# Adaptive-norm block with a routed feed-forward: group 0's rows, routing layout and the last weighted sum rearranged

## Chip, cores and metric
One core of a Trainium2 chip runs the whole block in one launch. The metric is the device time of one execution in microseconds (us). The engines are TensorE (PE, its weight loads PEld), VectorE (DVE), ScalarE (ACT), GpSimd (POOL) and SyncE (SP), which here only issues DMAs. "Idle before" is the time an engine stood still ahead of an instruction.

## What is computed
x is 4 sequences of 1024 tokens of 256 features. Everything is f32.

```
mod = silu(c) @ wmod                  # six rows of 256 per sequence: sa, ca, ga, sb, cb, gb (ga, gb at least 0.25 in size)
h = layernorm(x) * (1 + ca) + sa
x = x + ga * attention(h)             # two running sums over time with rotors exp(i t f) and exp(i 10 h Wk), then @ Wo
h = layernorm(x) * (1 + cb) + sb      # 4096 tokens
logits = h @ router_w                 # 16 experts
w, idx = top_k(softmax(logits), 2)    # equal logits: the lower expert first
rank = how many earlier tokens chose this expert in the same choice; kept if rank < 640
y = sum over the two kept choices of w * down(silu(gate(h)) * up(h)), by the expert chosen
x = x + gb * y
```

## The kernel before
**Attention.** The sequences are cut in windows of 512 tokens, 8 groups in all (g), and the 1024 channels in 8 blocks of 128 (cb). One unit u is one block of one group: 64 units, u = 8 g + cb. In the loop over units, VectorE does `turns(u + 1)`, then the products, running sums and probe of unit u (L1133, L1141, L1142, L1156, L1165, L1177). GpSimd makes the odd products (L1483), the position heads (L1491), starts a DMA that adds one tile to the other, and adds the parts to `mixed` (L1505). TensorE computes keys for u + 1 (L599) and values (L608), one user of the shared bank, and the output projection of unit u - 4 (`project_out`, L526) into two banks that collect a group. With the eighth unit of a group goes a correction (L523, weights `fix`). `fix` is made in units 10 and 11 and copied by ScalarE (L829).

**Rows of a group.** When group g - 1's projection is complete, in unit cb = 3 of group g, VectorE runs `read_heads` (L1105 x4 scales the banks, L1109 x4 adds the input rows). After that ScalarE sums (cb = 3), squares (cb = 4) and shifts the rows (cb = 5), GpSimd makes the factor (`rstd`, cb = 4), TensorE transposes them (cb = 7). SyncE waits for `x2_done`, stores the rows, loads those of g + 2 and, after `h2n_done`, the input rows of g. `project_out` of the group's first unit waits for `x2_done`, as it overwrites the banks.

**Tail.** After the loop TensorE projects units 60 to 63 with waits for `mixed`; VectorE makes unit 63's `mixed` itself (L1276, L1279), reads the last rows (L1105, L1109), norms them (L1082 to L1295), and TensorE transposes them and computes the last logits. ScalarE copies the logits of 4 tiles at a time to `logits`.

**Routing.** `logits` is [128, 32 tiles, 16 experts]. VectorE takes, for each of two choices, the maximum (L1313), marks it (L1315), multiplies with a falling expert number (L1316), takes the maximum (L1317) and writes the one-hot (L1318), whose memory order is expert, then tile, since the scan (L1322) and the matmuls behind it run along tiles. L1320 masks the first choice. Each step waits for the one before. L1331 to L1353 turn ranks into block and position. Then come 8 chunks of 4 tiles: GpSimd's distances (L1560), ScalarE's Abs and Relu, VectorE's position one-hots (L1365, 8 instructions of 128 elements) and row numbers (L1369, L1370), TensorE's matmuls (L681). GpSimd computes distances at most one chunk ahead: it waits for chunk i - 2's tables.

**Experts.** 79 blocks of 128 slots: GpSimd gathers rows and scatters results by indirect DMA, TensorE does transposes and three products.

**Last weighted sum.** 16 steps of two tiles. SyncE loads the two results of each token (8 buffers, L460), ScalarE scales the first in place (L1062), VectorE adds the second times its weight (L1431 x2), multiplies by gb (L1443), adds the residual (L1438), and SyncE stores (L464). A load of step 9 + s is issued after the store of step s.

## Time and profile before

| | |
|---|---|
| median of 3 runs (lowest, highest) | 873.82 us (872.15, 875.9) |
| the profiled execution, and its span | 877.31 us, 875.6 us |
| PE busy | 703.7 us, 80% |
| DVE busy | 614.6 us, 70% |
| POOL busy | 596.7 us, 68% |
| ACT busy | 463.7 us, 53% |
| DMA moved | 113.56 MB, mean 130 GB/s |
| chain that ended last | PE 41%, DVE 21%, POOL 14%, issue 10%, DMA 9%, ACT 3% |

The shares are means over stages with different limits, so each edit has to be read in its own stretch: attention to about 505 us, routing from 505 to 579, expert blocks to 826, the last weighted sum from 833 to the end.

### The profile page before, as it was taken

How to read it: one execution, taken by the hardware profiler on the slowest of the kernel's cores; microseconds unless marked ns; L12 is line 12 of the kernel's file. 1: busy time of each engine (PE TensorE's matmuls, PEld its weight loads, DVE VectorE, ACT ScalarE, POOL GpSimd, SP SyncE). 2: the span in 40 equal slices, each digit the busy share in tenths (PEclk: the TensorE clock that was granted, in tenths of full speed). 3: DMA queues.
4: the chain of work that ended last, by engine and by line, in shares of the span. 5: the costliest groups of instructions: out<-in, count | busy, mean ns of one | idle time of the engine just before them, and what ended most of it. 6: DMA issues, size and time to landing. Idle time of an engine off the chain costs nothing.

```text
span 875.6 us, 11894 instructions
## 1 busy us (share of the span) xinstructions
PE 703.7 (80%) x2529; PEld 424.1 (48%) x2531; DVE 614.6 (70%) x1080; ACT 463.7 (53%) x1277; POOL 596.7 (68%) x668
## 2 busy tenths in 40 slices
PE   3998898989989799898998730469999999999700
PEld 2344464555545456454564630335666656556400
DVE  2599969998999989999999779932222222222368
ACT  3796656778767778668855211613333333333342
POOL 6677749878878789787887511347777777777700
PEclk9999999999989999999999955569999999999955
DMA  4534335748448475564654579022222222222297
GB/s 144 193 73 96 73 72 114 178 100 238 94 100 230 103 197 117 120 172 94 160 105 97 144 234 348 19 85 85 84 84 84 84 86 88 78 84 85 67 328 253
DMA packets 67615, 113.56 MB, mean 130 GB/s; under 512 B 8880, under 2 KB 46768, under 8 KB 67568
## 3 DMA queue, kind: packets, MB, share of 16 engines
q0 software_dynamic: 16656, 53.75, 27.4%
q1 hardware_dynamic: 48800, 59.27, 19.9%
q8 instruction: 16, 0.26, 0.1%
q10 hardware_dynamic: 2112, 0.01, 0.1%
q14 instruction: 31, 0.25, 0.1%
HBM read 48.66 MB, written 31.33 MB: 91 GB/s over the span
## 4 chain that ended last, share of the span: by engine, by line
PE 41%; DVE 21%; POOL 14%; issue 10%; DMA 9%; ACT 3%; DVEq 1%; SPq 0%; POOLq 0%; ACTq 0%
PE ps L711 16%; PE ps L727 8%; POOL position_heads L1491 6%; DMA position_heads<-egu 6%; PE ps L599 4%; PE ps L608 3%; DVE egu L1156 3%; PE ps L526 3%; POOL egu L1483 3%; POOL head_parts L1505 2%; PE ps L703 2%; PE ps L719 2%; DVE egu L1142 2%; DVE ps L1165 2%; DVE trig L1365 2%
## 5 line engine op out<-in xcount | busy, mean ns | idle before, releaser
L1491 POOL TENSOR_TENSOR position_heads<-egu,rotor_tables 128x1024 f32<-128x1024 f32 x64 | 139.6, 2181 | 59.7 <-DVE egu L1156 56.7
L599 PE MATMUL ps<-egu,attention_weights 128*128 128x512 f32 x256 | 139.1, 670 | 43.5 <-DVE turns L1116 41.8
L711 PE MATMUL ps<-egu,xgT 128*128 x316 | 152.2, 604 | 2.9 <-issue 1.2
L1412 DVE TENSOR_TENSOR head_parts<-head_parts,ps 128x256 f32<-128x256 f32 x79 | 33.3, 421 | 146.5 <-ACT head_parts L1011 146.5
L526 PE MATMUL ps<-attention_weights,head_parts 128*128 128x256 f32 x512 | 125.0, 389 | 4.9 <-POOL head_parts L1505 4.9
L608 PE MATMUL ps<-egu,attention_weights 128*128 128x512 f32 x256 | 126.7, 619 | 0.0
L1011 ACT ACTIVATE head_parts<-ps 128x256 f32<-128x256 f32 x79 | 30.3, 384 | 142.7 <-PE ps L711 142.7
L1505 POOL TENSOR_TENSOR head_parts<-position_heads 128x512 f32<-128x512 f32 x63 | 95.9, 1523 | 14.3 <-DMA position_heads<-egu 14.2
L526 PEld LDWEIGHTS ps<-attention_weights,head_parts 128*128 128x128 f32 x512 | 95.4, 194 | 17.9 <-POOL head_parts L1505 5.3
L1599 POOL DMA_INDIRECT y_scratch<-xr_and_h,row_indices x79 | 79.7, 1009 | 25.4 <-issue 20.6
L599 PEld LDWEIGHTS ps<-egu,attention_weights 128*128 128x128 f32 x256 | 49.6, 205 | 95.4 <-DVE turns L1116 54.4
L1595 POOL DMA_INDIRECT xa<-h_scratch,row_indices x79 | 78.9, 999 | 20.6 <-issue 14.4
L1483 POOL TENSOR_TENSOR egu<-egu,rotor_tables 128x512 f32<-128x512 f32 x64 | 76.8, 1200 | 17.0 <-ACT egu L809 13.1
L608 PEld LDWEIGHTS ps<-egu,attention_weights 128*128 128x128 f32 x256 | 52.7, 206 | 69.7 <-issue 67.6
L727 PE MATMUL ps<-rotor_tables,h2T 128*128 x316 | 81.4, 380 | 0.6 <-ACT h2T L1015 0.6
L1177 DVE TENSOR_TENSOR egu<-ps,trig 128x1024 f32<-128x1024 f32 x64 | 78.3, 1223 | 1.1
L711 PEld LDWEIGHTS ps<-egu,xgT 128*128 128x128 f32 x316 | 54.3, 192 | 45.5 <-issue 45.3
L865 ACT ACTIVATE abs_turns<-turns 128x512 f32<-128x512 f32 x64 | 39.8, 622 | 38.8 <-DVE turns L1116 38.0
L809 ACT ACTIVATE egu<-ps,gate_cols 128x256 f32<-128x256 f32 x64 | 30.3, 474 | 56.2 <-PE ps L608 55.9
L1408 DVE COPY xgT<-ps 128x256 f32<-128x256 f32 x79 | 33.5, 425 | 37.2 <-PE ps L703 37.2
L1499 POOL DMA_DIRECT2D position_heads<-egu x63 | 55.6, 882 | 4.5 <-DVE egu L1177 3.5
L727 PEld LDWEIGHTS ps<-rotor_tables,h2T 128*128 128x128 f32 x316 | 53.9, 190 | 5.2 <-issue 1.1
(209 smaller groups left out, 1339.0 us busy)
## 6 DMA issues: line engine op xcount, KB each, us to landing
position_heads<-egu POOLq DMA_DIRECT2D x63, 512.0 KB, 4.9
y_scratch<-xgT SPq DMA_DIRECT2D x8, 1024.0 KB, 8.1
egu<-y_scratch SPq DMA_DIRECT2D x16, 512.0 KB, 8.3
xa<-in_L_attn_x_dram SPq DMA_DIRECT2D x8, 512.0 KB, 4.0
xr_and_h<-in_L_attn_x_dram SPq DMA_DIRECT2D x8, 512.0 KB, 4.9
x_scratch<-xr_and_h SPq DMA_DIRECT2D x8, 512.0 KB, 3.4
egu<-in_L_ffn_gate_w_dram SPq DMA_DIRECT2D x16, 256.0 KB, 6.2
egu<-in_L_ffn_up_w_dram SPq DMA_DIRECT2D x16, 256.0 KB, 6.4
```

The lines of the kernel that those rows point to most:

```text
L526: last = nc.tensor.matmul(ps[:, WO + q // 2, (q % 2) * D:(q % 2 + 1) * D], mixed[:, u % 4, q * P:(q + 1) * P], wo[:, cb, :], start=(cb == ...
L599: last = nc.tensor.matmul(ps[:, U, :], wk[:, k, cb * P:(cb + 1) * P], hT[:, g % 2, k, :], start=(k == 0), stop=(k == KT - 1))
L608: last = nc.tensor.matmul(ps[:, V + u % 2, :], wv[:, k, cb * P:(cb + 1) * P], hT[:, g % 2, k, :], start=(k == 0), stop=(k == KT - 1))
L711: last = nc.tensor.matmul(ps[:, 2 + (s - 1) % 2, :], xgT[:, k, (s - 1) % 4, :], egu_v[:, ds(e, 1), k, :], start=(k == 0), stop=(k == KT - 1))
L727: last = nc.tensor.matmul(ps[:, 6 + (s - 3) % 2, 0:D], hidT[:, k, (s - 3) % 4, :], edn_v[:, ds(e, 1), k, :], start=(k == 0), stop=(k == KT ...
L1177: v.tensor_tensor(heads_a[:, s, :, :].rearrange("p r (par i) -> p r par i", par=2), pair(EA).unsqueeze(2).to_broadcast([P, 2, 2, HW]), tri ...
L1483: gp.tensor_tensor(odd_p[:, s, :, :], v_odd[:, s, :].unsqueeze(1).to_broadcast([P, 2, HW]), tab[:, cb, :, HW:WIN], ALU.mult).then_inc(odd_ ...
L1491: gp.tensor_tensor(heads_p[:, s, :, :].rearrange("p r (par i) -> p r par i", par=2), sums_p[:, s, :, :].unsqueeze(2).to_broadcast([P, 2, 2 ...
L1499: gp.dma_start(heads_p[:, u % 2, :, :], heads_a[:, u % 2, :, :], accum_op=ALU.add).then_inc(kinds_in[u % 2], 16)
L1505: gp.tensor_tensor(mixed[:, u % 4, :], heads_p[:, u % 2, 0, :], heads_p[:, u % 2, 1, :], ALU.add).then_inc(mixed_done, 1)
L1595: gp.indirect_dma_start(out=xg[:, s4, :], out_offset=None, in_=h2_d, in_offset=bass.IndirectOffsetOnAxis(ap=idxc[:, s4, 0:1], axis=0)).the ...
L1599: gp.indirect_dma_start(out=y_d, out_offset=bass.IndirectOffsetOnAxis(ap=idxc[:, s4, 1:2], axis=0), in_=ysb[:, s8, :], in_offset=None).the ...
```

## The change
Five edits. (1) For group 0 alone, `read_heads` and the sums, squares, factor and shift behind it run one unit later. (2) The last group's correction matmuls run ahead of the last four projections. (3) `logits`, the mask, the choices and the exponentials are [expert, tile] in memory, and the choices are made in three pieces (24, 4 and 4 tiles): the first choice of 24 tiles ahead of the last `read_heads`, the second behind the last norm, then those of 4 tiles, the last 4 when their logits are there. GpSimd's iotas go ahead of the last `rstd`. (4) The position one-hots of a chunk are two instructions of 512 elements. (5) In the last weighted sum ScalarE writes to PSUM, VectorE adds there and multiplies from PSUM, and GpSimd adds the residual; the loops are written out.

```diff
+            def project_fix(g):
+                for q in range(Q // 2):
+                    for k in range(KT):
+                        nc.tensor.matmul(ps[:, WO, q * D:(q + 1) * D], hT[:, g % 2, k, HW + q * P:HW + (q + 1) * P],
+                                         fix[:, k, :], start=False, stop=False, skip_group_check=True)
...
+                    if g < NG - 1:
+                        project_fix(g)
...
+            project_fix(NG - 1)
             project_out(NU - 4)
...
                 for s in range(8):
-                    wait(pe, pos_done, i * 8 + s + 1)
+                    if s % 4 == 0:
+                        wait(pe, pos_done, i * 2 + s // 4 + 1)
...
-                if cb == 3 and g:
+                if cb == (4 if g == 1 else 3) and g:
                     sums_of_x2(g - 1)
-                if cb == 4 and g:
+                if cb == (5 if g == 1 else 4) and g:
                     squares_of_x2(g - 1)
-                if cb == 5 and g:
+                if cb == (6 if g == 1 else 5) and g:
                     ln_apply(xn2, xr, rs2, sh2, rstd2_done, 2 * g, h2n_done)
...
+            for i in range(NT // 2):
+                act.wait_ge(y_in[i % LH], 16 * (i // LH + 1))
+                wait(act, cgb_done, i - 7)
+                for n in range(2):
+                    last = act.activation(ps[:, i % 8, n * D:(n + 1) * D], yl[:, i, n, 0, :], ACT.Copy,
+                                          scale=wgt[:, 0, i * 2 + n:i * 2 + n + 1])
+                last.then_inc(cw0_done, 1)
...
-                if cb == 3 and g:
+                if cb == (4 if g == 1 else 3) and g:
                     read_heads(g - 1)
...
+            def choose(k, n0, n1):
+                src = (logits_e, lmask)[k][:, :, n0:n1]
+                eq, one_hot = eqt[:, k, :, n0:n1], ohe[:, k, :, n0:n1]
+                step_(v.tensor_reduce(m1[:, k, n0:n1], of_tile(src), AX.X, ALU.max))
+                step_(v.tensor_tensor(eq, src, over_e(m1[:, k, n0:n1]), ALU.is_equal))
+                step_(v.tensor_tensor(eq, eq, e16.unsqueeze(2).to_broadcast([P, E, n1 - n0]), ALU.mult))
+                step_(v.tensor_reduce(first[:, n0:n1], of_tile(eq), AX.X, ALU.max))
+                step_(v.tensor_tensor(one_hot, eq, over_e(first[:, n0:n1]), ALU.is_equal))
+                if k == 0:
+                    step_(v.scalar_tensor_tensor(lmask[:, :, n0:n1], one_hot, NEG, src, ALU.mult, ALU.add))
...
+            dve.wait_ge(rt_iota, 2)
+            dve.wait_ge(lg_copied, NG - 2)
+            choose(0, 0, NT - 2 * Q)
 
             read_heads(NG - 1)
...
+            choose(1, 0, NT - 2 * Q)
+            dve.wait_ge(lg_copied, NG - 1)
+            choose(0, NT - 2 * Q, NT - Q)
+            choose(1, NT - 2 * Q, NT - Q)
             dve.wait_ge(rt_iota, 5)
             dve.wait_ge(lg_copied, NG)
...
+            choose(0, NT - Q, NT)
+            choose(1, NT - Q, NT)
...
-            step_(v.tensor_tensor(eqt, oh, ps[:, A:A + 2, :].rearrange("p k (e n) -> p k n e", n=NT), ALU.mult))
+            step_(v.tensor_tensor(eqt, ohe, ps[:, A:A + 2, :].rearrange("p k (e n) -> p k e n", n=NT), ALU.mult))
...
-            step_(v.tensor_reduce(rsel[:, :, :], eqt, AX.X, ALU.add))
+            step_(v.tensor_reduce(rsel[:, :, :], eqt.rearrange("p k e n -> p k n e"), AX.X, ALU.add))
...
-                    v.tensor_scalar(pos_hot[:, c, s, :], iota_b, posf[:, k, ds(i * 4 + n, 1)], None,
-                                    ALU.is_equal).then_inc(pos_done, 1)
+                for k in range(2):
+                    v.tensor_tensor(pos_hot[:, c, 4 * k:4 * k + 4, :], iota_b.unsqueeze(1).to_broadcast([P, 4, P]),
+                                    posf[:, k, ds(i * 4, 4)].unsqueeze(2).to_broadcast([P, 4, P]), ALU.is_equal).then_inc(pos_done, 1)
...
+            def gated_sum(i):
+                dve.wait_ge(cw1_done, i + 1)
+                v.tensor_tensor(yl[:, i, :, 0, :], ps[:, i % 8, :].rearrange("p (n d) -> p n d", n=2),
+                                modr[:, 2 * i // TB:2 * i // TB + 1, GB, :].to_broadcast([P, 2, D]),
+                                ALU.mult).then_inc(cgb_done, 1)
+            for i in range(NT // 2):
+                dve.wait_ge(cw0_done, i + 1)
+                for n in range(2):
+                    last = v.scalar_tensor_tensor(ps[:, i % 8, n * D:(n + 1) * D], yl[:, i, n, 1, :],
+                                                  wgt[:, 1, i * 2 + n:i * 2 + n + 1], ps[:, i % 8, n * D:(n + 1) * D],
+                                                  ALU.mult, ALU.add)
+                last.then_inc(cw1_done, 1)
+                if i:
+                    gated_sum(i - 1)
+            gated_sum(NT // 2 - 1)
...
-                if cb == 4 and g:
+                if cb == (5 if g == 1 else 4) and g:
                     rstd(var2a_done, g, rs2, sh2, ve2, nm2, g, rstd2_done)
-            rstd(var2_done, 1, rs2, sh2, ve2, nm2, NG, rstd2_done)
...
             gp.iota(e16, [[-1, E]], base=E, channel_multiplier=0, allow_small_or_imprecise_dtypes=True).then_inc(rt_iota, 1)
+            rstd(var2_done, 1, rs2, sh2, ve2, nm2, NG, rstd2_done)
...
+            pool.wait_ge(x2_in, 16 * B)
+            for i in range(NT // 2):
+                pool.wait_ge(cgb_done, i + 1)
+                gp.tensor_tensor(x2all[:, 2 * i:2 * i + 2, :], x2all[:, 2 * i:2 * i + 2, :], yl[:, i, :, 0, :],
+                                 ALU.add).then_inc(csum_done, 1)
```

## Rows read from the trace of the kernel before
**Rows 1.** Stretch, length; busy PE, PEld, DVE, ACT, POOL; clock, DMA share, GB/s.
```profile
200.00:250.00 50.00, 44.79 (x154) 27.35 (x154) 46.69 (x72) 35.77 (x101) 39.48 (x31) 0.91 0.61 149
833.00:842.00 9.00, 0.00 (x0) 0.00 (x0) 3.12 (x7) 2.24 (x7) 0.00 (x0) 0.50 0.78 270
842.00:863.00 21.00, 0.00 (x0) 0.00 (x0) 19.79 (x40) 13.53 (x39) 0.00 (x0) 0.50 1.06 396
```

**Rows 2.** Timeline, units 11 to 13: start, length, engine, line, [idle before <- releaser].
```profile
116.52 0.68 DVE L1116 SCALAR_TENSOR_TENSOR turns<-rounded_turns,ps 128x512 f32<-128x512 f32 x1
...
120.74 0.36 ACT L829 ACTIVATE even_fix<-ps 128x256 f32<-128x256 f32 x1
...
124.98 1.67 DVE L1105 SCALAR_TENSOR_TENSOR ps<-ps,inv_sqrt_t,mod_rows 128x256 f32<-128x256 f32 x4 [7.79 <-PE ps L526]
...
126.70 0.60 ACT L851 ACTIVATE rounded_turns<-ps 128x512 f32<-128x512 f32 x1 [5.59 <-PE ps L599]
...
127.88 0.75 DVE L1133 SCALAR_TENSOR_TENSOR ps<-ps,gate_cols,rotor_tables 128x512 f32<-128x512 f32 x1
...
133.71 0.68 DVE L1116 SCALAR_TENSOR_TENSOR turns<-rounded_turns,ps 128x512 f32<-128x512 f32 x1
...
134.44 2.78 PE L599 MATMUL ps<-egu,attention_weights 128*128 128x512 f32 x4 [3.90 <-DVE turns L1116]
```

**Rows 3.** Timeline, end of the attention stage.
```profile
494.22 3.50 PE L526 MATMUL ps<-attention_weights,head_parts 128*128 128x256 f32 x8 [4.87 <-POOL head_parts L1505]
...
496.51 2.27 DVE L1276 TENSOR_TENSOR egu<-egu,position_heads 128x1024 f32<-128x1024 f32 x1 [2.37 <-POOL position_heads L1491]
...
499.73 1.89 PE L523 MATMUL ps<-even_fix,egu 128*128 128x256 f32 x8
...
503.38 1.67 DVE L1105 SCALAR_TENSOR_TENSOR ps<-ps,inv_sqrt_t,mod_rows 128x256 f32<-128x256 f32 x4 [3.87 <-PE ps L526]
```

**Rows 4.** Timeline, the choices on VectorE.
```profile
517.96 0.69 DVE L1313 TENSOR_REDUCE top_logit<-logits 128x32 f32<-128x512 f32 x1 [6.05 <-issue]
...
520.86 2.38 DVE L1318 TENSOR_TENSOR choices<-attention_weights,first_index 128x512 bf16<-128x512 f32 x1
...
523.27 1.01 DVE L1320 SCALAR_TENSOR_TENSOR attention_weights<-choices,logits 128x512 f32<-128x512 bf16 x1
...
529.62 2.29 DVE L1322 TENSOR_TENSOR_SCAN rounded_turns<-choices,xa 128x1024 bf16<-128x1024 bf16 x1
...
534.37 1.86 DVE L1331 TENSOR_TENSOR attention_weights<-choices,ps 128x1024 f32<-128x1024 bf16 x1
...
542.01 0.22 DVE L1347 TENSOR_TENSOR far_if_dropped<-far_if_dropped,ranks 128x64 f32<-128x64 f32 x1
```

**Rows 5.** Timeline, chunks of the position tables.
```profile
559.72 2.37 DVE L1365 TENSOR_SCALAR trig<-abs_turns,pos_f 128x128 bf16<-128x128 bf16 x8
...
560.13 1.26 POOL L1560 TENSOR_TENSOR head_parts<-abs_turns,blk_f 128x632 f32<-128x632 f32 x1
...
562.01 0.48 DVE L1369 SCALAR_TENSOR_TENSOR xr_and_h<-head_parts,row_ids_of_tiles 128x316 bf16<-128x316 f32 x1
...
565.89 1.38 DVE L1365 TENSOR_SCALAR trig<-abs_turns,pos_f 128x128 bf16<-128x128 bf16 x8
```

**Rows 6.** Timeline, last weighted sum.
```profile
841.88 0.20 ACT L1060 ACTIVATE spare<-one 128x1 f32<-128x1 f32 x1 [2.24 <-DMA egu<-y_scratch]
...
855.46 0.69 DVE L1438 TENSOR_TENSOR attention_weights<-attention_weights,egu  x1 [0.17 <-DVE egu L1443]
...
863.49 0.20 ACT L1060 ACTIVATE spare<-one 128x1 f32<-128x1 f32 x1 [0.94 <-DMA egu<-y_scratch]
...
872.13 0.69 DVE L1438 TENSOR_TENSOR attention_weights<-attention_weights,egu  x1 [0.17 <-DVE egu L1443]
```

**Rows 7.** Page, part 5, costliest groups: busy, mean ns of one, idle before.
```profile
L1505 POOL TENSOR_TENSOR head_parts<-position_heads 128x512 f32<-128x512 f32 x63 | 95.9, 1523 | 14.3 <-DMA position_heads<-egu 14.2
...
L1177 DVE TENSOR_TENSOR egu<-ps,trig 128x1024 f32<-128x1024 f32 x64 | 78.3, 1223 | 1.1
```

More of the change, by code:

```diff
@@ L520, in project_out @@
                         pe.wait_ge(fix_done, KT)
-                    for q in range(Q // 2):
-                        for k in range(KT):
-                            nc.tensor.matmul(ps[:, WO, q * D:(q + 1) * D], hT[:, g % 2, k, HW + q * P:HW + (q + 1) * P],
-                                             fix[:, k, :], start=False, stop=False, skip_group_check=True)
+                    if g < NG - 1:
+                        project_fix(g)
                 for q in range(Q):
@@ L1053, in _ @@
             act.wait_ge(wgt_done, 1)
-            with act.Fori(0, 2) as h:
-                for s in range(LH):
-                    i = h * LH + s
-                    act.wait_ge(y_in[s], h * 16 + 16)
-                    act.wait_ge(cw0_done, i)
-                    act.activation(spare[:, 8 + s:9 + s], one[:, 0:1], ACT.Copy)
-                    for n in range(2):
-                        last = act.activation(yl[:, ds(i, 1), n, 0, :], yl[:, ds(i, 1), n, 0, :], ACT.Copy,
-                                              scale=wgt[:, 0, ds(i * 2 + n, 1)])
-                    last.then_inc(cw0_done, 1)
+            for i in range(NT // 2):
[5 more added lines that the diff above has]
+                last.then_inc(cw0_done, 1)
         @block.vector
@@ L1271, in _, with step_, over_e, of_tile @@
                     dve.wait_ge(modr_done, 4)
+            chain[0] = 0
+            def step_(ins):
+                link(ins, rt)
+            def over_e(ap):
+                return ap.unsqueeze(1).to_broadcast([P, E, ap.shape[-1]])
+            def of_tile(ap):
+                return ap.rearrange("p e n -> p n e")
+            def choose(k, n0, n1):
[8 more added lines that the diff above has]
+                    step_(v.scalar_tensor_tensor(lmask[:, :, n0:n1], one_hot, NEG, src, ALU.mult, ALU.add))
             u = NU - 1
@@ L1309, in _ @@
             dve.wait_ge(wo_done, NU)
[L1310 to L1321 removed]
+            choose(0, NT - Q, NT)
+            choose(1, NT - Q, NT)
             v.tensor_tensor_scan(cum.rearrange("p k e n -> p (k e n)"), oh_flat[:, 1:1 + 2 * NE], segm, 0.0,
                                  ALU.add, ALU.mult).then_inc(rt_count, 1)
[L1324 removed]
+            step_(v.tensor_tensor(expo, logits_e[:, :, :], over_e(m1[:, 0, :]), ALU.subtract))
             v.tensor_tensor(m1[:, 1, :], m1[:, 1, :], m1[:, 0, :], ALU.subtract).then_inc(rt_exp_in, 1)
@@ L1359, in hot_chunk @@
             def hot_chunk(c, i):
-                for s in range(8):
-                    k, n = s // 4, s % 4
-                    if s == 0 and not isinstance(i, int):
-                        dve.wait_ge(map_mm, i - 1)
-                    v.tensor_scalar(pos_hot[:, c, s, :], iota_b, posf[:, k, ds(i * 4 + n, 1)], None,
-                                    ALU.is_equal).then_inc(pos_done, 1)
+                if not isinstance(i, int):
+                    dve.wait_ge(map_mm, i - 1)
+                for k in range(2):
+                    v.tensor_tensor(pos_hot[:, c, 4 * k:4 * k + 4, :], iota_b.unsqueeze(1).to_broadcast([P, 4, P]),
+                                    posf[:, k, ds(i * 4, 4)].unsqueeze(2).to_broadcast([P, 4, P]), ALU.is_equal).then_inc(pos_done, 1)
                 dve.wait_ge(dist_done, i + 1)
```

53 lines of the change are left out of this document (8 added, 45 removed).

## Prediction
> **What bounds the kernel now.** I read the busy time by stretch first, then the chain of waits, then the order of time around each edited place. The attention stage (to about 500 us) runs one unit of work after another at VectorE's pace: in the stretch shown it is busy 46.7 of 50 us, beside 44.8 on TensorE and 39.5 on GpSimd [rows 1]. The expert blocks behind them belong to TensorE, and the change does not touch them. Between the two stages, and in the last 40 us, VectorE's instructions carry most of the chain. The edits lie in five places, and each is read where it stands.
>
> **A. First group's rows one unit later.** The reader should look at the idle time ahead of L1105 in unit 11: VectorE has done the turns at 116.52 and then waits 7.79 us for the last projection of group 0 [rows 2]. That projection stands behind the correction copy of ScalarE (L829, 120.74), which stands behind other ScalarE work [rows 2]. Only this group has that copy, and the change moves only this group's reading, so nothing of the kind is won elsewhere. Moved one unit on, the body of unit 11 runs in the gap. It lasts 133.71 - 127.88 = 5.83 us [rows 2]: 117.2 to 123.1. Then VectorE must have the rounded turns of unit 13. TensorE computes their keys after the projection, and ScalarE rounds them at 126.70 for 0.60 [rows 2]; this is what is late next. So: turns at 127.35, 0.6 long; the row reading (127.88 - 124.98 = 2.90 [rows 2]) to 130.85; and the products of unit 12 at 130.9. Before they stand one step of 0.59 behind the turns at 133.71 [rows 2], at 134.3. VectorE wins 3.4 us. The move adds a wait too: TensorE's first projection of group 1 writes the banks being read, so it waits until 130.9, with the keys of unit 14 queued behind it. They start at 130.9 + 1.8 = 132.7, still ahead of 134.44 [rows 2], and VectorE wants them, rounded, only at 136.7. The moved sums, squares and shift of ScalarE and GpSimd, and SyncE's store of these rows with the two loads behind it, are next used a unit or more later; they cost nothing while ScalarE keeps its idle time (5.59 before 126.70 [rows 2]). As VectorE is nearly full from here to the end of the stage [rows 1], the shift should last; a little may be lost in other waits. I take -3.2, bounds 0 and -4.5 (the second if TensorE, less idle at 134, also keeps its full clock).
>
> **B. Last projection and the first part of the choices.** The correction matmuls of the last group (L523 at 499.73, 1.89 long [rows 3]) stand between the last mixed heads and the last projection, and VectorE waits to 503.38 [rows 3]. The new place is ahead of a wait of 4.87 us on TensorE [rows 3], which hides them: the last projection is done about 1.75 us earlier (the 1.89 less the overlap of its end with the next pass), at 501.6. But VectorE now makes six choice steps on 384 elements in that wait, from 499.5. A contiguous step is 0.69 for 512 elements and about 0.22 for 64 [rows 4], so (0.69 - 0.22) / 448 = 1.05 ns an element over a fixed 0.16: 0.56 for 384, 0.59 with the step to the next. Two of the six are reductions that now read with a step of 32 elements. No row shows such a read in f32. The nearest is L1320, whose bf16 input is read with a step of 32: 1.01 for 512, 1.66 ns an element [rows 4]. By it a reduction of 384 is 0.80. Sum: 4 x 0.59 + 2 x 0.83 = 4.0, done at 503.5. The 1.75 won is used up: +0.1, bounds -0.4 and +0.5. The iotas moved forward are over before VectorE needs them.
>
> **C. The choices.** Before, two passes over 512 elements fill 517.96 to 529.62, 11.7 us, of which the two scattered writes of the one-hot (L1318) take 2.38 each, 4.3 ns an element [rows 4]. In the new order of axes these writes are contiguous and cost an ordinary step. In front of 517.96 VectorE is idle 6.05 us [rows 4]. Into it go the second choice of 24 tiles (3 x 0.59 + 2 x 0.83 = 3.4) and both choices of 4 tiles (11 steps of 64 elements at 0.25 to 0.30, 3.0): 6.4, so 0.4 late. Behind the last logits stand 11 more small steps, 3.0. The scan then starts at 521.4 instead of 529.62: -8.2. Behind the scan, the two products over 1024 elements (L1331, 1.86 [rows 4], and its twin) read in order and fall to 1.23, and the two reductions over 1024, which read in order before, rise by about as much at 1.66 ns: 0 together. If stepped f32 reads cost nothing extra, it is -0.6 in the idle time's overrun and last steps and -1.3 in these: -10.1. I take -8.2, since the only stepped read on record is dear. Everything up to the first expert block moves with it: the late weights are loaded behind the attention stage on SyncE's queue, independent of the choices, and have the whole stretch for it.
>
> The Trainium skill (SBUF — State Buffer, section "SBUF: two separate sides") says that reads crossing from one 16-byte line to the next pay a penalty, and gives no figure. By that rule the reductions are dearer, as L1320 suggests [rows 4], and C is -8.2; without it C would be -10.1.
>
> **D. Position tables.** Per chunk, eight VectorE instructions become two of 512 elements. The eight take 1.38 when GpSimd is silent (565.89) and 2.37 when it computes distances (560.13, 1.26 long) [rows 5]: 1.0 of stall from GpSimd's instruction. Two steps of 0.6 cost 1.2, no more than the eight do alone, so the only large gain would be the 1.0 of stall. But the new instruction reads two SBUF tensors. The row that resembles it is L1276, also with two SBUF inputs: it took 2.27 beside a GpSimd addition [rows 3], where the same count with one input from PSUM takes 1.223 [rows 7]. So the stall stays. A chunk now lasts (565.89 - 559.72) / 2 = 3.08, of which 562.01 - 559.72 = 2.29 is the table part and 0.8 the rest [rows 5]. It becomes 1.2 + 0.8 + 1.0 to 1.4. Fewer and longer instructions can also hold GpSimd back. I take +0.5 for the six chunks that overlap. Bounds: +2 (1.4 of stall in each chunk), and -6 if the pair runs freely (1.0 in each of six).
>
> The Trainium skill (SBUF — State Buffer, "Who interferes with whom") has a VectorE instruction with two SBUF inputs contend with a GpSimd one that reads SBUF, and one with a single SBUF input not. By that rule D gains nothing and the last stage's adds run undisturbed; a sum that ignored it would be 6.5 us lower. L1276 [rows 3] agrees.
>
> **E. Last weighted sum.** VectorE sets the pace: from the eighth to the sixteenth sum it takes (872.13 - 855.46) / 8 = 2.08 us each, while the last input is there at 863.49 [rows 6]. The change takes the residual (0.69 [rows 6]) away, 1.4 remains; GpSimd adds it. Its rate: L1505, two SBUF inputs, 512 elements, mean 1.52 [rows 7], beside its own DMA issues; L1560, 632 elements without one, takes 1.26 [rows 5]. I take 1.3 and 0.1 of waiting. What is late next is the DMA. In 842 to 863 it moves 396 GB/s at a share of 1.06 [rows 1], so it is full. 16 loads and the 7 stores queued ahead of the last one are 10.2 MB, and 9 x 0.27 = 2.4 of them are moved by 842 [rows 1]: 842 + 7.8/0.396 = 861.7 for the last load, at best, and 863.5 as now at worst. From the middle, 862.6: ScalarE 0.8 (two of 256 elements, L829's 0.36 [rows 2] and a little more from SBUF), VectorE 0.9 for its pair and 0.7 for the gate, GpSimd 1.3, the last sum at 866.3, against 872.13 + 0.69 = 872.8 [rows 6]. GpSimd's pace alone: the third input is there at 841.88 [rows 6], the same steps give the second sum at 845.6, and 14 x 1.4 more is 865.2. So -6.5; bounds -8 and, with GpSimd at 1.65, -4.
>
> **Sum.** -3.2 + 0.1 - 8.2 + 0.5 - 6.5 = -17.3. The profiled execution took 877.3 (span 875.6 and 1.7 around it), so its like would take 860.0. It lies 3.5 above the median of the runs, 873.8, so the prediction for a median is 856.5.
>
> **The rivals.**
> (1) The two table instructions run free of GpSimd: D is -6.0, total 850.0. For it: L1369, with two SBUF inputs, shows no stall, though GpSimd is idle then. Against it L1276. 0.12.
> (2) The shift of A is absorbed, as other engines' waits take its place: 859.7. For it: TensorE now waits with keys behind it. 0.15.
> (3) GpSimd adds at 1.65: 859.0. 0.12.
> (4) Stepped f32 reads cost as much as the stepped writes, 4.3 ns: +1.0 for each of four reductions of 384 and +2.7 for each of two of 1024, 9.4 in all: 865.9. 0.06.
> (5) Slower than before. TensorE waits in a new place in unit 12, and if the units then settle in an order in which its keys always come out of an idle stretch, they run at the lower clock: 2.78 instead of 1.98 (the keys at 134.44, after 3.90 idle [rows 2]), 0.8 a unit on the chain. Over the 52 units left that is +42; it eats the gain from 22 units on. All of them: 898. 0.03. Against it: the order of later groups does not change.
> (6) The choices don't fit under their waits because a step is dearer at small sizes (0.35 each for 33 steps): +3, 859.5. 0.04.
> Forecast as written: 0.48.
>
> **How the numbers follow.** The forecast's own range is 852.5 to 860.5. With rivals 1, 2, 3 and 6 inside, the range is 849.5 to 863.5. Half a per cent, 4.4 us, is about what a measurement can tell from no change. All cases but rival 5 end more than that below 873.8; several losses together could reach "same". Faster 0.95, same 0.02, slower 0.03.
>
> **What would show it.** A: the wait ahead of L1105 in group 0 gone, the next turns waiting on ScalarE, products of unit 12 near 131. B: the last row reading still near 503.5, behind the choices and not behind TensorE. C: the scan near 521.5, choice reductions of 384 at 0.8 and one-hot writes at 0.56. D: a chunk of 3.0 to 3.4, table instructions of 0.69 and of 1.7. E: DMA full to 862, GpSimd's adds at 1.3, last store 6 to 7 us sooner after the first load. I am wrong if the attention stage's later units change their period, if reductions take over 1 us, or if chunks fall to 2.1.

## The result, and the profile after

The changed kernel takes 866.97 us (median of 9 runs, 861.34 to 870.99), the kernel before 875.19 on the same chips: a ratio of 0.9896, 95% interval 0.9871 to 0.9921. A later measurement of the same two gave 864.55 and 874.78, 0.9882 [0.9851, 0.9912]. It is 8 to 10 us faster, where 17.3 were forecast; the median was to be 856.5 and the range ended at 863.5. The profiled execution took 869.67 us, its span 867.6 (875.6 before).

Two lines of the page of the changed kernel, busy time by engine and the chain that ended last:

```profile
PE 709.7 (82%) x2530; PEld 429.2 (49%) x2531; DVE 606.3 (70%) x1038; ACT 461.1 (53%) x1261; POOL 622.6 (72%) x684
...
PE 41%; POOL 18%; DVE 18%; issue 9%; DMA 9%; ACT 4%; POOLq 0%; SPq 0%; DVEq 0%; ACTq 0%
```

VectorE lost 8.3 us of busy time and GpSimd gained 25.9 (sixteen residual additions are 20 of them). Of the chain, VectorE's share fell from 21% to 18% and GpSimd's rose from 14% to 18%. These shares say nothing of where the gain was lost. For that I cut the span at instructions that both kernels have, read from VectorE's and GpSimd's order of time. "Turns 12" is the start of the turns computed for unit 12, at 116.52 before [rows 2]; turns 13 start at 133.71 [rows 2]. The numbers are us between starts, except that the last stretch ends with the span; "again" is the second measurement of the changed kernel, "rows only" an experiment below.

| stretch | before | after | again | rows only | forecast of the change |
|---|---|---|---|---|---|
| turns 12 to turns 18 | 49.14 | 48.95 | 48.94 | 48.96 | -3.2 |
| turns 18 to turns 63 | 316.12 | 318.44 | 315.06 | 318.56 | 0 |
| turns 63 to last row reading | 21.60 | 21.67 | 21.63 | 21.73 | +0.1 |
| last row reading to scan | 26.24 | 17.94 | 17.94 | 26.23 | -8.2 |
| scan to end of the tables | 38.37 | 38.00 | 38.01 | 38.36 | +0.5 |
| first gather to last scatter | 259.22 | 260.68 | 260.14 | 259.32 | 0 |
| last scatter to the end | 44.76 | 42.10 | 41.79 | 44.38 | -6.5 |

Three parts came within 0.9 us of their forecast, the first and the last did not, and the expert blocks lost up to 1.5 us. The longest stretch differs by 3.4 us between two executions of the same kernel, which is more than any verdict on a single part can bear, so the experiments below are read by stretch first and by the median second. This difference goes with the granted clock: over the 14 profiled executions of this document the stretch takes 312.8 to 313.0 us where its mean granted clock is 0.96, 315.1 to 316.1 where it is 0.95, and 316.4 to 318.6 where it is 0.94. The same kernel had 0.94 in the first execution and 0.95 in the second; why is not shown.

**Group 0's rows.** VectorE of the changed kernel, with the idle time before each:

```profile
127.01 0.69 DVE L1119 SCALAR_TENSOR_TENSOR turns<-rounded_turns,ps 128x512 f32<-128x512 f32 x1 [4.05 <-ACT rounded_turns L858]
...
136.71 0.69 DVE L1119 SCALAR_TENSOR_TENSOR turns<-rounded_turns,ps 128x512 f32<-128x512 f32 x1 [0.29 <-ACT rounded_turns L858]
138.40 0.76 DVE L1136 SCALAR_TENSOR_TENSOR ps<-ps,gate_cols,rotor_tables 128x512 f32<-128x512 f32 x1 [1.01 <-ACT egu L816]
...
157.78 0.69 DVE L1119 SCALAR_TENSOR_TENSOR turns<-rounded_turns,ps 128x512 f32<-128x512 f32 x1 [0.62 <-ACT rounded_turns L858]
159.47 0.76 DVE L1136 SCALAR_TENSOR_TENSOR ps<-ps,gate_cols,rotor_tables 128x512 f32<-128x512 f32 x1 [1.00 <-ACT egu L816]
```

This answers to [rows 2]. The 7.79 us of idle time is gone; turns wait 4.05 for ScalarE in their place, and turns 14 start 20.52 behind turns 12, where they started 23.61 behind: 3.1 won. Turns 15 are still 2.0 ahead of before by that measure, turns 18 only 0.2. Then three waits that the kernel before does not have, 1.01, 0.62 and 1.00, take 2.6 back. TensorE shows why, first after and then before:

```profile
127.90 0.60 PE L539 MATMUL ps<-ident,xa 128*128 128x128 f32 x4
130.64 3.12 PE L531 MATMUL ps<-attention_weights,head_parts 128*128 128x256 f32 x8 [2.15 <-DVE xr_and_h L1112]
133.56 2.49 PE L604 MATMUL ps<-egu,attention_weights 128*128 128x512 f32 x4
...
138.03 1.89 PE L531 MATMUL ps<-attention_weights,head_parts 128*128 128x256 f32 x8
```

```profile
128.65 1.89 PE L526 MATMUL ps<-attention_weights,head_parts 128*128 128x256 f32 x8
...
140.11 1.89 PE L526 MATMUL ps<-attention_weights,head_parts 128*128 128x256 f32 x8
```

TensorE reaches its transposes at the same time in both (127.90 and 128.21; the two executions are 0.3 apart already at turns 12). The projection, however, now waits 2.15 us for the rows, and most of it and of the keys runs at 1.2 GHz (granted clock 0.50 from 131.4 to 134.7, where it is 1.00 before): 3.12 and 2.49 us for what costs 1.9 at 2.4 GHz. The next group of eight matmuls starts at 138.03, against 140.11 - 0.3 = 139.8. TensorE won 1.8 us where VectorE won 3.1, and VectorE had to fall back to it, to the 2.0 of turns 15. The second half of the loss is the moved shift of ScalarE:

```profile
151.35 0.64 PE L539 MATMUL ps<-ident,egu 128*128 128x128 f32 x4 [2.62 <-ACT egu L801]
151.82 3.58 PE L531 MATMUL ps<-attention_weights,head_parts 128*128 128x256 f32 x8
```

TensorE waits 2.62 us for the shifted rows with the projection and the keys queued behind, again at the low clock (3.58 us; granted clock 0.50 from 151.8 to 155.2). This takes the lead from 2.0 to 0.2.

**Choices and tables.** VectorE around the last row reading and the scan:

```profile
504.66 0.56 DVE L1298 SCALAR_TENSOR_TENSOR attention_weights<-choices,logits 128x384 f32<-128x384 bf16 x1
505.25 1.67 DVE L1108 SCALAR_TENSOR_TENSOR ps<-ps,inv_sqrt_t,mod_rows 128x256 f32<-128x256 f32 x4
...
516.62 0.56 DVE L1296 TENSOR_TENSOR choices<-attention_weights,first_index 128x384 bf16<-128x384 f32 x1
...
522.93 0.23 DVE L1296 TENSOR_TENSOR choices<-attention_weights,first_index 128x64 bf16<-128x64 f32 x1
523.19 2.29 DVE L1338 TENSOR_TENSOR_SCAN rounded_turns<-choices,xa 128x1024 bf16<-128x1024 bf16 x1
```

The reading stands behind the choices and the scan follows the last small step at once; a step on 384 elements is 0.56, on 64 elements 0.22 to 0.26, a reduction of 384 0.80 to 0.82. One chunk of the tables after, VectorE and GpSimd in order of time:

```profile
540.91 1.28 DVE L1380 TENSOR_TENSOR trig<-abs_turns,pos_f 128x512 bf16<-128x512 bf16 x2
...
541.15 0.50 POOL L1569 TENSOR_TENSOR spare<-one 128x1 f32<-128x1 f32 x1 [2.10 <-DVE xr_and_h L1385]
...
541.61 1.69 POOL L1570 TENSOR_TENSOR head_parts<-abs_turns,blk_f 128x632 f32<-128x632 f32 x1
542.12 1.53 DVE L1384 SCALAR_TENSOR_TENSOR xr_and_h<-head_parts,row_ids_of_tiles 128x316 bf16<-128x316 f32 x1
...
543.56 0.48 DVE L1385 SCALAR_TENSOR_TENSOR xr_and_h<-head_parts,row_ids_of_tiles 128x316 bf16<-128x316 f32 x1
543.96 1.28 DVE L1380 TENSOR_TENSOR trig<-abs_turns,pos_f 128x512 bf16<-128x512 bf16 x2
```

The two table instructions show no stall (0.64 each). It is now in L1384, which took 0.48 in the kernel before (L1369 there) and takes 1.53, and in GpSimd's distances, 1.26 before [rows 5] and 1.69 now, behind a write of one scratch column that takes 0.50. The chunk is 3.05 us (543.96 - 540.91), against 3.08.

**Last sum.** The last inputs and the additions, and then the windows of that stretch (us, busy time of PE, PEld, DVE, ACT, POOL, granted clock, DMA share, GB/s):

```profile
857.45 0.87 ACT L1065 ACTIVATE ps<-egu,weights 128x256 f32<-128x256 f32 x2 [1.12 <-DMA egu<-y_scratch]
...
858.35 0.88 DVE L1448 SCALAR_TENSOR_TENSOR ps<-egu,weights,ps 128x256 f32<-128x256 f32 x2 [0.52 <-ACT ps L1065]
859.14 1.28 DVE L1441 TENSOR_TENSOR egu<-ps,mod_rows 128x512 f32<-128x512 f32 x2
859.90 2.48 POOL L1618 TENSOR_TENSOR attention_weights<-attention_weights,egu 128x512 f32<-128x512 f32 x2 [0.73 <-DVE egu L1441]
```

```profile
842.00:863.00 21.00, 0.00 (x0) 0.00 (x0) 15.36 (x32) 7.89 (x19) 15.39 (x13) 0.50 0.99 364
863.00:866.00 3.00, 0.00 (x0) 0.00 (x0) 0.00 (x0) 0.00 (x0) 0.00 (x0) 0.50 0.27 92
866.00:867.60 1.60, 0.00 (x0) 0.00 (x0) 0.00 (x0) 0.00 (x0) 0.00 (x0) 0.50 0.00 0
```

ScalarE has the last input at 857.45, 31.95 us behind the last scatter (32.65 before). The last addition ends at 862.38 and the last store is through at 864.4, from where the DMA share is 0.00 to the end at 867.6: from the last addition to the end it is 5.2 us, from the last DMA 3.2. Before, it was 2.7 from the last sum (872.13 + 0.69 [rows 6] to 875.6) and 0.75 from the last DMA, which went on to 874.8.

### The profile page after: what moved, and what is told of

It is laid out like the page before. It is cut to its first block, busy times and chain, and to the rows that moved or that the text cites. A ratio compares the mean times of both kernels' runs of the same rounds, so it can differ in the third digit from the quotient of the medians.

```text
span 867.6 us, 11635 instructions
## 1 busy us (share of the span) xinstructions
PE 709.7 (82%) x2530; PEld 429.2 (49%) x2531; DVE 606.3 (70%) x1038; ACT 461.1 (53%) x1261; POOL 622.6 (72%) x684
## 4 chain that ended last, share of the span: by engine, by line
PE 41%; POOL 18%; DVE 18%; issue 9%; DMA 9%; ACT 4%; POOLq 0%; SPq 0%; DVEq 0%; ACTq 0%
PE ps L718 17%; PE ps L734 8%; POOL position_heads L1501 7%; DMA position_heads<-egu 5%; PE ps L604 4%; PE ps L613 3%; PE ps L531 3%; POOL egu L1493 3%; POOL head_parts L1515 3%; DVE egu L1159 3%; PE ps L710 2%; PE ps L726 2%; DMA egu<-y_scratch 2%; DVE egu L1145 2%; DVE ps L1144 2%
## 5 line engine op out<-in xcount | busy, mean ns | idle before, releaser
L1501 POOL TENSOR_TENSOR position_heads<-egu,rotor_tables 128x1024 f32<-128x1024 f32 x64 | 139.7, 2183 | 50.6 <-DVE egu L1159 47.1
L531 PE MATMUL ps<-attention_weights,head_parts 128*128 128x256 f32 x512 | 128.4, 396 | 5.0 <-POOL head_parts L1515 2.9
L858 ACT ACTIVATE rounded_turns<-ps 128x512 f32<-128x512 f32 x64 | 37.7, 588 | 38.7 <-PE ps L604 38.7
```

Source lines behind the costliest of these rows:

```text
L531: last = nc.tensor.matmul(ps[:, WO + q // 2, (q % 2) * D:(q % 2 + 1) * D], mixed[:, u % 4, q * P:(q + 1) * P], wo[:, cb, :], start=(cb == ...
L1501: gp.tensor_tensor(heads_p[:, s, :, :].rearrange("p r (par i) -> p r par i", par=2), sums_p[:, s, :, :].unsqueeze(2).to_broadcast([P, 2, 2 ...
```

## The experiments

All ratios are to the kernel before on the same chips.

**The changed kernel again, and its two uncertain parts apart.**

> The changed kernel, timed beside the three others of this group and looked at in a second profile. If the attention stage's loss of 1.8 us against before (the last units' turns) belongs to the change, the turns of unit 56 come again at 433 us and those of unit 63 at 483.5. If it is a matter of the execution, they move by a microsecond or two either way. Last stage: 5 us again between the last sum and the end if the stores' backlog decides, 2.8 as before if not. Ratio 0.990.

864.55 us, 0.9882 [0.9851, 0.9912]. Its stretches stand in the table above: the places of the loss are the same in both executions, and what differs is the stretch from turns 18 to turns 63, so that turns 63 start at 479.9 and not at 483.6. From the last addition to the end it is 5.2 us again; that the stores' backlog makes these 5.2, as the expectation has it, is refuted below.

The kernel before with edit 1 alone:

```diff
-                if cb == 3 and g:
+                if cb == (4 if g == 1 else 3) and g:
                     read_heads(g - 1)
```

and the same for the sums, squares, shift and factor.

> The kernel before with group 0's rows moved one unit on and nothing else. Theory (the moved norm makes TensorE wait for its transposes in unit 15): turns of unit 14 3.4 us earlier than before, those of unit 18 only 0.5 earlier, median -0.5 us, ratio 0.999. Forecast on record: -3.2 us, ratio 0.996. Rival (the move disturbs later groups): over 1 us slower.

875.76 us, 1.0007 [0.9994, 1.002]; turns 12 to 14 in 20.52 us, 3.1 less than before, and turns 12 to 18 in 48.96, 0.2 less. The changed kernel without edit 1 (the same lines put back):

> The changed kernel with group 0's rows back in their old unit. Theory: 0.5 us slower than the changed kernel, ratio against before 0.990 to 0.991. If the move costs the attention stage 1.8 us, it is that much faster than the changed kernel, 0.988.

865.83 us, 0.9892 [0.987, 0.9914]; turns 12 to 18 in 49.14. Both ways round, edit 1 is worth 0.2 us in this stretch. The medians do not show it: with edit 1 alone the kernel is no faster than before, and without it the changed kernel lies within the interval of the changed kernel.

The changed kernel with the last sum of the kernel before (ScalarE and VectorE in SBUF, VectorE adds the residual):

```diff
+                        x2i = x2all[:, ds(i * 2 - 2, 2), :]
+                        v.tensor_tensor(x2i, x2i, yl[:, ds(i - 1, 1), :, 0, :].rearrange("p i n d -> p (i n) d"),
+                                        ALU.add).then_inc(csum_done, 1)
...
-                gp.tensor_tensor(x2all[:, 2 * i:2 * i + 2, :], x2all[:, 2 * i:2 * i + 2, :], yl[:, i, :, 0, :],
-                                 ALU.add).then_inc(csum_done, 1)
```

> The changed kernel with the last weighted sum of the kernel before. Theory (DMA sets the end of that stage, the sum's new form is worth 2.7 us): ratio 0.993, from the last scatter's issue to the end 44.8 us against 42.1. Forecast on record: the new form is worth 6.5 us, so this one is 6.5 slower than the changed kernel, ratio 0.997.

866.76 us, 0.9892 [0.9867, 0.9916]; last scatter to end 44.57. In the seven profiled executions with edit 5 as it stands this stretch is 41.2 to 42.1, mean 41.7, and in the three with the old last sum 44.4 to 44.8, mean 44.6: edit 5 is worth 2.8 us and not 6.5. The medians of this measurement, 866.76 and 864.55, put it at 2.2. The ratio expected, 0.993, lies outside the interval; the changed kernel too came out below its 0.990.

**Group 0's normalisation back in its old units.** Only the row reading and the sums stay a unit later:

```diff
-                if cb == (5 if g == 1 else 4) and g:
+                if cb == 4 and g:
                     squares_of_x2(g - 1)
-                if cb == (6 if g == 1 else 5) and g:
+                if cb == 5 and g:
                     ln_apply(xn2, xr, rs2, sh2, rstd2_done, 2 * g, h2n_done)
```

and the same for GpSimd's factor.

> The changed kernel, but group 0's squares, factor and shift stay in their old units, so that only the row reading and the sums are a unit later. Theory (TensorE's transposes in unit 15 wait for the late shift, its clock falls, and the keys of units 17 and 18 come late): the wait of 2.6 us ahead of those transposes goes, the turns of unit 18 come 1.5 to 1.9 us sooner after those of unit 12 (47.1 to 47.4 against 48.95). Rival (the gain is lost to the wait for the rows and to the slow clock in units 12 to 14 alone): 48.95 as it is.

863.32 us, 0.9867 [0.9836, 0.9898]. Turns 12 to 18 in 48.20 us: 0.75 better, where 47.1 to 47.4 was expected. VectorE, and then ScalarE's last square and the rounding behind it:

```profile
136.85 0.76 DVE L1136 SCALAR_TENSOR_TENSOR ps<-ps,gate_cols,rotor_tables 128x512 f32<-128x512 f32 x1 [1.01 <-ACT egu L816]
...
143.72 0.69 DVE L1119 SCALAR_TENSOR_TENSOR turns<-rounded_turns,ps 128x512 f32<-128x512 f32 x1 [0.95 <-ACT rounded_turns L858]
```

```profile
140.07 0.49 ACT L951 ACTIVATE egu<-xr_and_h,neg_mean 128x256 f32<-128x256 f32 x1
...
143.11 0.58 ACT L858 ACTIVATE rounded_turns<-ps 128x512 f32<-128x512 f32 x1
```

TensorE's 2.62 and VectorE's 0.62 and 1.00 of idle time are gone, so the place of the squares, factor and shift did cause them. A wait of 0.95 for ScalarE's rounding stands in a unit that had none. The order in ScalarE's queue explains it: the sums stay a unit later and the squares do not, so both now run in one unit, 136.6 to 140.8, ahead of the work that ends in this rounding. The lead over before is down to 0.95 at turns 15, where the changed kernel still had 2.0, but it is kept to turns 18. The theory is right on the cause and missed what the edit itself costs. No run has the squares late and the shift early.

**The constants of the tables in PSUM.** So that every VectorE instruction of a chunk has one input in SBUF:

```diff
+            iota_ps = ps[:, U, 0:P]
+            step_(v.tensor_copy(iota_ps, iota_b))
+            rows_ps = ps[:, U, P:P + NT]
+            step_(v.tensor_copy(rows_ps, row_hi[:, :]))
...
-                    v.tensor_tensor(pos_hot[:, c, 4 * k:4 * k + 4, :], iota_b.unsqueeze(1).to_broadcast([P, 4, P]),
+                    v.tensor_tensor(pos_hot[:, c, 4 * k:4 * k + 4, :], iota_ps.unsqueeze(1).to_broadcast([P, 4, P]),
...
-                rows = row_hi[:, ds(i * 4, 4)].unsqueeze(2).to_broadcast([P, 4, NBLK])
+                rows = rows_ps[:, ds(i * 4, 4)].unsqueeze(2).to_broadcast([P, 4, NBLK])
```

> The changed kernel with the two small constant operands of a chunk (the column numbers and the row numbers of the tiles) copied to PSUM first, so that each VectorE instruction of the chunk has one SBUF input. Theory (two SBUF inputs wait for GpSimd's reading instruction, and hold it up): the row-number instructions fall from 1.52 to 0.48, GpSimd's distances from 1.70 to 1.25, the chunk from 3.04 to 2.1, where ScalarE is next; 5 to 6 us in all. Rival (the chunk is held by the order of its waits): 3.04 as it is.

857.45 us, 0.9809 [0.979, 0.9829]. Scan to end of tables 31.18 instead of 38.0, 6.8 us from two small copies, where 5 to 6 were expected; a chunk of 1.98:

```profile
538.40 0.48 DVE L1389 SCALAR_TENSOR_TENSOR xr_and_h<-head_parts,ps 128x316 bf16<-128x316 f32 x1
...
539.18 1.28 DVE L1385 TENSOR_TENSOR trig<-ps,pos_f 128x512 bf16<-128x512 f32 x2
539.42 0.19 POOL L1574 TENSOR_TENSOR spare<-one 128x1 f32<-128x1 f32 x1 [0.59 <-DVE xr_and_h L1390]
...
539.56 1.24 POOL L1575 TENSOR_TENSOR head_parts<-abs_turns,blk_f 128x632 f32<-128x632 f32 x1
```

The distances take 1.24, the row numbers 0.48, and nothing shows a stall. Only the first of the two constants in PSUM:

> The changed kernel with only the position constant of the tables in PSUM; the row numbers stay in SBUF, so the instruction after the tables still has two SBUF inputs. Theory (any VectorE instruction with two SBUF inputs waits for GpSimd's distances, and the one stall of about 1.0 a chunk falls on whichever comes under it): the stall moves on to the instructions with row numbers, a chunk of 2.5 to 3.0, scan to last table 35 to 38. Rival (only the long table instructions are exposed, so freeing them is enough): a chunk of 2.0, scan to last table 31.2 as with both constants moved.

858.22 us, 0.9824 [0.9798, 0.9851]; scan to end of tables 32.74, a chunk of 2.28. Neither side had it:

```profile
540.17 1.27 DVE L1383 TENSOR_TENSOR trig<-ps,pos_f 128x512 bf16<-128x512 f32 x2
...
540.54 1.24 POOL L1573 TENSOR_TENSOR head_parts<-abs_turns,blk_f 128x632 f32<-128x632 f32 x1
541.37 0.77 DVE L1387 SCALAR_TENSOR_TENSOR xr_and_h<-head_parts,row_ids_of_tiles 128x316 bf16<-128x316 f32 x1
```

The stall did move on to the row numbers, as the theory has it, but L1387 loses only 0.3: the distances, now undisturbed at 1.24, start beside the table instructions and are nearly done when it comes. What a stall costs is what is left of the overlap, not a fixed 1.0. And the eight short table instructions in the changed kernel:

```diff
-                for k in range(2):
-                    v.tensor_tensor(pos_hot[:, c, 4 * k:4 * k + 4, :], iota_b.unsqueeze(1).to_broadcast([P, 4, P]),
-                                    posf[:, k, ds(i * 4, 4)].unsqueeze(2).to_broadcast([P, 4, P]), ALU.is_equal).then_inc(pos_done, 1)
+                for s in range(8):
+                    k, n = s // 4, s % 4
...
+                    v.tensor_scalar(pos_hot[:, c, s, :], iota_b, posf[:, k, ds(i * 4 + n, 1)], None,
+                                    ALU.is_equal).then_inc(pos_done, 1)
```

> The changed kernel with the eight single table instructions a chunk in place of the two long ones, and TensorE waiting for each. Theory (the two forms cost the same beside GpSimd, since the stall only moves): a chunk of 3.08, scan to last table 38.4 instead of 38.0, time of the changed kernel or 0.4 more, ratio 0.987 to 0.990. Rival (the reordering of the axes, not the table form, set the chunk): 38.0 as well; the two are told apart by what L1384's stall is: 0.48 here against 1.52 in the changed kernel, with the stall of 1.0 back in the table instructions.

866.57 us, 0.99 [0.9871, 0.9929]; scan to end of tables 38.36, a chunk of 3.09:

```profile
544.58 2.37 DVE L1380 TENSOR_SCALAR trig<-abs_turns,pos_f 128x128 bf16<-128x128 bf16 x8
...
546.87 0.48 DVE L1384 SCALAR_TENSOR_TENSOR xr_and_h<-head_parts,row_ids_of_tiles 128x316 bf16<-128x316 f32 x1
```

The stall is back in the table instructions (2.37 for eight) and out of L1384. The theory holds to the hundredth: edit 4 saved 0.4 us, and the stall is the same in either form. The Trainium skill (SBUF — State Buffer, section "Who interferes with whom") has an instruction with two SBUF inputs contend with a GpSimd instruction that reads SBUF, and says of `tensor_scalar` that it can enter a fast mode that also takes the port pair shared with GpSimd; outside such a mode one SBUF input does not contend. 1.53, 2.37 and, with both constants in PSUM, 0.48 agree; whether `tensor_scalar` was in that mode no run here shows.

**The end of the last sum.** The residual of the last two sums by VectorE, behind its own work:

```diff
+            dve.wait_ge(x2_in, 16 * B)
+            for i in range(NT // 2 - 2, NT // 2):
+                dve.wait_ge(csum_done, i)
+                dve.wait_ge(cgb_done, i + 1)
+                v.tensor_tensor(x2all[:, 2 * i:2 * i + 2, :], x2all[:, 2 * i:2 * i + 2, :], yl[:, i, :, 0, :],
+                                ALU.add).then_inc(csum_done, 1)
...
-            for i in range(NT // 2):
+            for i in range(NT // 2 - 2):
```

> The changed kernel with the residual of the last two sums added by VectorE instead of GpSimd. From the last sum to the end it is 5.2 us in each look at the changed kernel, 2.7 where VectorE adds. Theory (GpSimd has closing work of its own behind its last instruction, which lay hidden while it finished early): 2.7 to 3 again, and the kernel 2 us faster. Rival (the stores are behind, DMA decides): 5.2 minus at most what the sum is earlier.

863.53 us, 0.9864 [0.9848, 0.9881]; last scatter to end 39.47, 2.3 less:

```profile
855.30 1.26 POOL L1625 TENSOR_TENSOR attention_weights<-attention_weights,egu 128x512 f32<-128x512 f32 x1 [0.70 <-DVE egu L1441]
...
857.72 1.41 DVE L1460 TENSOR_TENSOR attention_weights<-attention_weights,egu 128x512 f32<-128x512 f32 x2
```

VectorE's last addition ends at 859.13 and the kernel at 862.1, 3.0 later; GpSimd's last ended at 856.56, and 5.2 us behind that is 861.8, so both ends now fall together. To ask the same without changing the last sum, the kernel before with one small write by GpSimd at the very end, for which no work waits:

```diff
             pipeline(pool, step, SLAG)
+            pool.wait_ge(csum_done, NT // 2)
+            gp.memset(spare[:, 8:9], 0.0)
```

> The kernel before, where GpSimd waits for the last of VectorE's sums and then writes one column of a scratch tile; nothing else is changed and no work waits for it. Theory (a kernel can end only some 5 us after GpSimd's last instruction, against 2.7 after VectorE's): the span ends 5.2 us after that instruction, so the tail from the last scatter is 44.8 + 2.4 = 47.2 and the time 2.2 to 2.8 us longer. Rival (the 5 us in the changed kernel are the last store's, which follows the last sum whoever makes it): no change, tail 44.8.

877.76 us, 1.0038 [1.002, 1.0056]: 3.0 us slower (1.7 to 4.9), for a write of 0.09 us.

```profile
866.29 0.69 DVE L1438 TENSOR_TENSOR attention_weights<-attention_weights,egu  x1 [0.17 <-DVE egu L1443]
867.04 0.09 POOL L1605 MEMSET spare<- 128x1 f32 x1 [40.69 <-DVE attention_weights L1438]
```

The write ends at 867.13 and the span at 872.3: 5.2 us, as behind the changed kernel's last addition. Last scatter to end is 47.0, near the 47.2 expected. The last sum ended at 866.98, whose usual 2.7 would have given 869.7. The stores are those of before, and the DMA share is 0.00 from 869.0 to the end, so the last store is not the cause.

The traces also show what the 2.7 behind VectorE's sum are. In all 14 profiled executions the span ends at the later of two times: 5.2 us behind GpSimd's last instruction, or 0.75 us behind the last DMA packet. With the old last sum it is the second: 2.0 us for the last store, and 0.75. In the run with VectorE's last additions it is the second too (DMA to 861.35, end at 862.1). So nothing waits for VectorE as such. What GpSimd does in the 5.2 us is not shown.

All late loads issued ahead of the stores:

```diff
                 load_y(LH + s, s)
-                store_sum(s)
-            with sp.Fori(LH, 2 * LH) as i:
+            with sp.Fori(0, 2 * LH) as i:
```

> The changed kernel with the eight late loads of the last stage issued ahead of all stores. Theory (the last load comes at the rate of a full DMA, 16 loads and 7 stores in 25.6 us): without the stores ahead of it the last load is there 21 to 22 us after the first, the last sum 3.5 us sooner; the end gains less, 1 to 2 us, as all 12.6 MB have to pass. Rival (the loads are bound by something else, such as the read side): 25 us again and nothing gained.

863.47 us, 0.9873 [0.9856, 0.9889]; last scatter to end 38.89, 2.8 less than the mean of 41.7, where 1 to 2 were expected. The last input is there 21.3 us behind the first instead of 25.6, and GpSimd's last addition ends at 855.10, 5.8 before the end; the last DMA packet ends 0.7 before it.

**The four edits together**, which is the fastest kernel found:

> The changed kernel with four further edits together: squares and shift of group 0 in their old units, the table constants in PSUM, the residual of the last two sums by VectorE, and all late loads issued ahead of the stores. Theory (the four save in different places and add up): scan to last table 31.2 us as with both constants in PSUM, first gather some 550 us, and from the last scatter to the end less than with either tail edit alone (39.5 and 38.9): the loads are then in 21 us after the first, VectorE's pace of 1.38 a sum sets the time and its last two adds follow, with 2.7 to 3.0 behind them, so 36.5 to 38. Time about 853 to 855, ratio 0.974 to 0.978. Rival (the two tail edits save the same time, since both only cut what stands behind the last load): tail 38.9 or more, ratio 0.978 to 0.981.

854.59 us, 0.9773 [0.9749, 0.9797]. The tables take 31.17, but the two tail edits do not add up: last scatter to end is 38.70, against 38.89 with the earlier loads alone. The ratio is inside the theory's range, the tail is not: there the rival is right, to 0.2. Windows of its last 11 us, columns as above:

```profile
842.00:844.00 2.00, 0.00 (x0) 0.00 (x0) 2.00 (x5) 0.71 (x2) 1.83 (x2) 0.50 1.09 385
846.00:848.00 2.00, 0.00 (x0) 0.00 (x0) 0.66 (x1) 0.00 (x0) 0.00 (x0) 0.50 1.09 384
848.00:850.00 2.00, 0.00 (x0) 0.00 (x0) 0.00 (x0) 0.00 (x0) 0.00 (x0) 0.50 1.07 378
850.00:851.00 1.00, 0.00 (x0) 0.00 (x0) 0.00 (x0) 0.00 (x0) 0.00 (x0) 0.50 1.01 349
851.00:852.00 1.00, 0.00 (x0) 0.00 (x0) 0.00 (x0) 0.00 (x0) 0.00 (x0) 0.50 0.69 235
```

VectorE's last addition ends at 846.66. DMA goes on at 378 to 385 GB/s to 850, since the stores now queue behind the loads. The last packet ends at 852.3, 0.7 before the end: the bytes set the end, and neither engine's addition does.

## Why the prediction was right or wrong

**A, wrong.** "VectorE wins 3.4 us" came true where it was reckoned, at the products of unit 12 (130.51 for 134.30, less the 0.33 by which turns 12 differ already: 3.5), and at turns 14 it is 3.1. The step that failed is "the shift should last", argued from VectorE being nearly full, with "they cost nothing" said of the moved sums and shift. VectorE was 46.7 of 50 busy, but TensorE was 44.8 [rows 1], and an engine cannot run ahead of one that feeds it. TensorE had won only 1.8, as its new wait of 2.15 and the low clock behind it used up the rest. I had worked out that wait (130.9) and priced it at nothing, because the keys came in time for the very next turns; what I should have followed is the same engine's next pass. The moved shift took nearly all the rest, from 2.0 ahead to 0.2; moving it back brought 0.75, as that edit cost 1.0 itself. -0.2 in place of -3.2; rival 2, with 0.15, was the right one, though 859.7 was not the time, since E fell short too.

**B and C, right.** The last reading came 0.07 later against +0.1 forecast, and the scan 8.30 earlier against 8.2, with the steps at the sizes used (0.56, 0.22, and 0.80 for the stepped reductions, taken from one row at 1.66 ns an element). Behind the scan the two products fell to 1.21 and 1.23 and the two reductions rose to 1.86, 0 together as forecast. No run has edits 2 and 3 apart; the parts are told by the trace of the stretch, which is 17.9 us in the eleven executions with both and 26.2 in the three without.

**D, right in time and half right in mechanism.** -0.4 against +0.5. "So the stall stays" held, shown by the runs with constants in PSUM and with the old form. It was expected in the table instructions at 1.7, and it fell on the instruction behind them and on GpSimd. The prediction told the rule of the Trainium skill (SBUF — State Buffer, section "Who interferes with whom") without its exception for fast modes; the old form has one SBUF input and loses 1.0 all the same [rows 5].

**E, wrong.** 2.8 in place of 6.5, outside its own bounds. Two terms were mis-sized. The larger: the sum ended at the last sum, 866.3 against 872.8, as though what follows were the same. It is 5.2 us after GpSimd's last addition, and was 2.7 after the last sum, which is the last store and 0.75: 2.5 lost. The other is the path behind the last input. I reckoned 3.7 us from it to the end of the last addition, and it took 4.93 (862.38 - 857.45): the gate of the sum before stands in front of the last one on VectorE (L1441 x2, 1.28), and GpSimd has two additions to make (L1618 x2, 2.48). 1.2 lost. The last input itself came 0.7 earlier against 0.9. The bound by GpSimd's pace took the sum of the third input for the second; with 13 more it is 863.8 and not 865.2. It decided nothing, as DMA came later.

**Not in the sum.** First gather to last scatter is 259.2 to 259.3 us in three kernels with the old order of before, and 259.0 to 260.7 in the eleven others, mean 260.0: 0.7 more. The first product of the first block, after and then before:

```profile
572.74 3.78 PE L718 MATMUL ps<-egu,xgT 128*128 x4 [0.31 <-issue]
...
576.73 2.77 PE L718 MATMUL ps<-egu,xgT 128*128 x4
```

```profile
579.64 3.45 PE L711 MATMUL ps<-egu,xgT 128*128 x4 [0.28 <-issue]
...
583.15 1.88 PE L711 MATMUL ps<-egu,xgT 128*128 x4
```

After, the second four matmuls are at the low clock too (2.77), before they are at the full one (1.88). With the 0.33 that the first four lose, that is 1.2 of the 1.46 in the pair shown; why the clock rose later was not tested.

**The parts add up.** -0.2 + 0.1 - 8.3 - 0.4 - 2.8 + 0.7 = -10.9, against 8.2 and 10.2 measured in the two comparisons, whose intervals reach 6.9 to 11.3 and 7.7 to 13.0. The long stretch of the attention stage moved by 3.4 us without any edit. The only edit ahead of it is edit 1: with it the mean of the stretch is 316.2 us over eleven profiled executions, without it 314.9 over three (312.8, 315.8, 316.1). At a scatter of 312.8 to 318.6 that shows no effect, but a loss of a microsecond there is not excluded either, and the median of the run with edit 1 alone would allow it.

## What to carry to other kernels

When a wait of one engine is filled with work, ask how far the engine that feeds it moved, and take the smaller of the two gains; two engines at 90% in the same stretch can hold each other. Before an instruction's form is changed to escape a stall, list the operands in SBUF of every instruction of the loop: the stall goes to whichever of them meets the other engine's, and copies of small constant operands in PSUM can free them. And a path is not over at the last instruction: in the trace of before, find the end of the last DMA packet and of each engine's last instruction, and what lies between them and the end of the span. An engine that finishes early there may still have closing time of its own, hidden until it comes last.

## What was not expected of the hardware

- The span ends 5.2 us after GpSimd's last instruction (seven profiled executions with edit 5 as it stands, and the write of 0.09 us) or 0.75 after the last DMA packet (the six others), whichever is later.
- Two copies into PSUM, 0.30 and 0.20 us, shortened each overlapped chunk by 1.07 us (3.05 to 1.98); a stall is the remainder of an overlap, 0.3 when the other engine's instruction started earlier beside one that it does not meet.
- Two executions of one kernel differed by 3.4 us in one stage of 315, at mean granted clocks of 0.94 and 0.95. Turns 12 start at 116.5 us before and at 114.5 in the kernel with the late write, which is the same to that point.
